# A graph layer with an expert layer: the bias of the first 20 products added by GpSimd to the copied rows

### What does this kernel compute?

```python
xn = layernorm(x)                                    # x: 625 x 512 f32
H_all = einsum('rod,nd->rno', W_rel, xn) + b_rel[:, None, :]   # 16 x 625 x 512
msg_to_heads = H_all[rel, tails]                     # 10625 edges
msg_to_tails = H_all[rel + R, heads]
agg = segment_sum(msg_to_heads, heads) + segment_sum(msg_to_tails, tails)
x = x + relu(xn @ W_self.T + b_self + agg)
x = x + moe_ffn(layernorm(x))                        # 16 experts, top 2, 512 -> 1024 -> 512
```

### Which lines change?

The bias of products 0 to 19 (four relations) is no longer a 13th matmul. A transfer of SyncE repeats the four biases over 125 partitions into the last four of the ten gather buffers, which are free until the gathers begin. In the loop GpSimd waits for each copied product, adds the bias in place in `h_sb`, and the store waits for GpSimd and not for ScalarE. The wait for the bias parts moves from product 0 to the first `mark`. Products 20 to 79 keep the matmul.

```diff
+ADDED = 4 * T
+            bias_rows = rows_sb[0:TP, ROWS - ADDED // T:ROWS]
 def store(i):
-    sp.wait_ge(h_taken, i + 1)
+    sp.wait_ge(h_added if i < ADDED else h_taken, i + 1)
...
     w_load(0)
     w_load(1)
+    sp.dma_start(bias_rows, b_rel[0:ADDED // T].unsqueeze(0).to_broadcast([TP, ADDED // T, D])).then_inc(bias_rows_loaded, 16)
...
 # on GpSimd, before the gathers
+    pool.wait_ge(bias_rows_loaded, 16)
+    for i in range(ADDED):
+        pool.wait_ge(h_taken, i + 1)
+        q.tensor_tensor(h_sb[:, i % OUTS], h_sb[:, i % OUTS], bias_rows[:, i // T], ALU.add).then_inc(h_added, 1)
+    pool.wait_ge(h_added, ADDED)
     pool.wait_ge(spare_cleared, 64)
...
 # on TensorE, product(i)
-        m.matmul(o, xt_lo[:, dc, at], wt_hi_sb[:, 1 - j % 2, dc], start=False, stop=False)
-    if i == 0:
-        pe.wait_ge(bias_ready, 1)
-    bias(o, j, True).then_inc(h_full, 1)
+        last = m.matmul(o, xt_lo[:, dc, at], wt_hi_sb[:, 1 - j % 2, dc], start=False, stop=(i < ADDED and dc == KC - 1))
+    if i >= ADDED:
+        last = bias(o, j, True)
+    last.then_inc(h_full, 1)
 def mark(t):
     if t == 0:
+        pe.wait_ge(bias_ready, 1)
```

More of the change, by code:

```diff
@@ L136, in build @@
         scale2_ready, xn_hi_ready = sem("scale2_ready"), sem("xn_hi_ready")
-        up_loaded, gate_hi, last_hot_ready, self_done = sem("up_loaded"), sem("gate_hi"), sem("last_hot_ready"), sem("self_done")
+        up_loaded, gate_hi, last_hot_ready, self_done, bias_rows_loaded, h_added = sem("up_loaded"), sem("gate_hi"), sem("last_hot_ready"), sem("self_done"), sem("bias_rows_loaded"), sem("h_added")
         x2_full, x2_copied, logits_full = sem("x2_full"), sem("x2_copied"), sem("logits_full")
         round_sems = range(steps.num, logits_full.num + 1)
-        assert len(round_sems) == 52 + OUTS
+        assert len(round_sems) == 54 + OUTS
         ln2_stored, gap_ready, exp_ready = sem("ln2_stored"), sem("gap_ready"), sem("exp_ready")
```

### Where does the old version spend its time?

How to read it: one execution, slowest core, us unless ns; L and a number is a source line. 1 busy time by engine, 2 the same in 40 slices (tenths; PEclk the granted TensorE clock), 3 DMA queues, 4 the chain that set the end, 5 groups by cost and what they waited for, 6 DMA issues and landing times. The chain is left out here.

```text
span 745.7 us, 10723 instructions
## 1 busy us (share of the span) xinstructions
PE 710.1 (95%) x3282; PEld 560.5 (75%) x3282; DVE 625.9 (84%) x1289; ACT 452.7 (61%) x639; POOL 310.1 (42%) x279
## 2 busy tenths in 40 slices
PE   5999999999999999999998699999999999999993
PEld 4877776777766777777765588888888888888882
DVE  8888978998989676776776899999998899999970
ACT  3433255553555556655546488877877888888851
POOL 3000067851778577887772033322232223333201
PEclk9999999999999999999999799999999999999998
DMA  7336488873888788887767889999999999999922
GB/s 216 105 126 239 138 267 302 280 234 124 270 278 282 245 266 265 296 289 237 210 199 252 311 325 355 394 402 392 396 363 394 378 374 366 380 386 387 351 86 28
DMA packets 52131, 208.55 MB, mean 280 GB/s; under 512 B 9497, under 2 KB 9894, under 8 KB 36854
## 3 DMA queue, kind: packets, MB, share of 16 engines
q1 hardware_dynamic: 32694, 149.65, 53.3%
q0 software_dynamic: 19392, 58.35, 27.3%
HBM read 180.17 MB, written 27.80 MB: 279 GB/s over the span
## 5 line engine op out<-in xcount | busy, mean ns | idle before, releaser
L387 POOL DMA_INDIRECT rows_sb<-h_dram,row_of x190 | 216.0, 1137 | 172.3 <-DVE row_of L535 86.9
L545 DVE TENSOR_TENSOR rows_lo<-rows_sb,rows_hi 128x512 fp32r<-128x512 f32 x175 | 119.8, 685 | 50.2 <-ACT rows_hi L674 49.8
L668 ACT COPY h_whole<-p_h 125x512 f32<-125x512 f32 x80 | 46.9, 587 | 150.3 <-PE p_h L792 150.3
L804 PE MATMUL p_h<-g_hi_sb,xt_hi_whole 128*125 128x512 f32 x320 | 128.7, 402 | 0.0
L805 PE MATMUL p_h<-g_lo_sb,xt_hi_whole 128*125 128x512 f32 x320 | 127.3, 398 | 0.0
L806 PE MATMUL p_h<-g_hi_sb,xt_lo_whole 128*125 128x512 f32 x320 | 127.1, 397 | 0.0
L674 ACT CAST rows_hi<-rows_sb 128x512 fp32r<-128x512 f32 x175 | 99.9, 622 | 26.1 <-DMA rows_sb<-h_dram,row_of 23.7
L1160 POOL DMA_INDIRECT tokens<-token_dram,rows_of_tokens x15 | 21.6, 1441 | 172.1 <-ACT rows_of_tokens L1443 131.2
L1208 DVE TENSOR_TENSOR u_lo_sb<-stage_up,u_hi_sb 128x2048 fp32r<-128x2048 f32 x34 | 76.4, 2286 | 0.9
L1208 DVE TENSOR_TENSOR d_lo_sb<-stage_down,d_hi_sb 128x2048 fp32r<-128x2048 f32 x32 | 71.8, 2286 | 4.1 <-ACT d_hi_sb L1428 4.1
L835 PE MATMUL p_sum<-rows_hi,seg_hot 128*125 128x512 f32 x175 | 71.8, 410 | 3.2 <-DVE rows_lo L545 2.9
(11 more groups left out here) (284 smaller groups left out, 1357.6 us busy)
## 6 DMA issues: line engine op xcount, KB each, us to landing
stage_up<-in_L_ffn_up_w SPq DMA_DIRECT2D x34, 1024.0 KB, 7.9
stage_gate<-in_L_ffn_gate_w SPq DMA_DIRECT2D x32, 1024.0 KB, 8.5
stage_down<-in_L_ffn_down_w SPq DMA_DIRECT2D x32, 1024.0 KB, 7.5
h_dram<-h_whole SPq DMA_DIRECT2D x80, 224.0 KB
stage_up<-in_L_gnn_W_rel SPq DMA_DIRECT2D x16, 1024.0 KB, 8.2
rows_sb<-h_dram,row_of POOLq DMA_INDIRECT x190, 4.9
h_dram<-h_whole SPq DMA_DIRECT2D x80, 26.0 KB
stage_gate<-in_L_ffn_down_w SPq DMA_DIRECT2D x2, 1024.0 KB, 11.1
```

Source lines behind the costliest of these rows:

```text
L387: q.indirect_dma_start(rows_sb[:, b % ROWS], None, h_dram[0:1 + made(n) * TP], bass.IndirectOffsetOnAxis(ap=row_of[:, b:b + 1].bitcast(U32 ...
L545: v.tensor_tensor(rows_lo[:, b % PARTS], rows_sb[:, b % ROWS], rows_hi[:, b % PARTS].bitcast(F32), ALU.subtract).then_inc(part_lo, 1)
L668: s.copy(h_sb[:, i % OUTS], p_h[0:TP, i % 2]).then_inc(h_taken, 1)
L804: m.matmul(o, xt_hi[:, dc, at], wt_hi_sb[:, 1 - j % 2, dc], start=(dc == 0), stop=False)
```

### What were the times without the change?

| | |
|---|---|
| time, median of 3 runs | 747.29 us (746.43 to 750.59) |
| the profiled execution | 747.44 us, its span 745.7 us |
| busy over the span | PE 95%, DVE 84%, ACT 61%, POOL 42% |
| busy in 30 to 90 us, mean of ten-us stretches | PE 10.00, DVE 9.01, ACT 3.25, POOL 0.00 of 10 |
| granted TensorE clock in 20 to 190 us | 1.00 |
| one low part of a quarter of a relation's weights (DVE, line 489) | 689 ns, 22 in 40 to 150 us |
| gather of one block (POOL, line 387), idle before the first | 86.9 us, until DVE wrote the list (line 535) |

### What was expected?

TensorE never rests in the first 20 products; with the adds, VectorE was to set the pace of products 4 to 19. Full hold: 747.3 + 13 - 1 = 759 us; less for VectorE's idle time, 757 us, between 743.5 and 765.

### Did it help?

Slower: a run takes 1.7% more time than it did.

The changed kernel takes 761.59 us (median of 10 runs, 759.48 to 765.19) against 748.95 us of the kernel before in the same measurements: a ratio of 1.0171, 95% interval 1.0144 to 1.0197. It is slower by 12.6 us. The profiled execution took 763.7 us and its span is 761.9 us, 16.2 us longer than before's. The two profiled executions lie 3.6 us further apart than the medians, so delays read from them are larger than 12.6 us by about as much.

The account below looks back on a forecast made before the run.

Parts of the forecast that it names:

- The matmuls give 0.23 us each, 4.6 us in all: TensorE's stream, first 20 products: each bias matmul taken out saves 0.23 us, 20 of them 4.6 us.
- VectorE decides whether that arrives: First 20 products: VectorE, close behind TensorE, settles whether the 4.6 us saved on TensorE shows in the time.
- A product costs VectorE 3.19 us of a period of 3.47: VectorE per product: one-hot pairs 2.64 us plus weight parts 0.55 us, leaving slack of about 0.28 us.
- The add takes 1.1 us, twice a fill of 512 columns: GpSimd's bias add: estimated at twice a 0.53 us fill, about 1.1 us, its own time off the path.
- VectorE is held for an add's length: VectorE beside GpSimd's adds: instructions wait while an add runs, so a product costs it 3.19 + 1.1 = 4.3 us.
- 1 us back in the first four products: Products without list columns, before product 4: they give back about 1 us.
- 13 us longer for products 4 to 19: The 16 products with list columns: TensorE's period follows VectorE's, 16 x (4.3 - 3.47) = 13 us longer.
- 757 us: Whole kernel: the predicted time, below the full hold's 759 us as some holds fall into VectorE's idle time.
- The period of each product grows evenly: Products 4 to 19: TensorE's period follows VectorE's cost per product, 4.3 us in place of 3.47.
- The first gathers move by a microsecond or two by themselves: Start of the gathers: the end of the adds moves the first ones by a microsecond or two.
- VectorE's idle time swallows part of the holds: VectorE during the adds: some holds fall into its idle time, so 757 us is predicted and not 759.

### Why was the prediction right: VectorE is held during the adds?

The cause of the loss is that VectorE's one-hots and weight parts are held while GpSimd adds. With the 20 adds put beside the kernel before, in the change's form but with nobody using their results, the matmuls kept and nothing else changed, the kernel took 761.5 us, 1.0185 times before's time; the changed kernel takes 1.0171 times. In the changed kernel VectorE's busy time until it reads the first edge list rose from 63.3 to 81.7 us for the same instructions, and the list was read at 109.6 us and no longer at 94.2.

Point by point:

- **The matmuls give 0.23 us each, 4.6 us in all.** Right. With the adds left out and the matmuls still gone, the last product came 4.1 us earlier, and the kernel took 742.97 us, a ratio of 0.9921 (its expert layer gets other tokens, which may have a part in that).
- **VectorE decides whether that arrives.** Right. With the adds in place, one matmul put back in 19 of the products left the time as it was (762.38 us), and so did three, 13.1 us of work for TensorE (761.83 us).
- **A product costs VectorE 3.19 us of a period of 3.47.** Close. It was summed from 5.5 pairs of one-hots a product; 85 pairs in 16 products are 5.3, and VectorE's busy time before was 3.12 us a product.
- **The add takes 1.1 us, twice a fill of 512 columns.** Too small: 1.29 us undisturbed, 1.44 in the mean. Its own time was off the path, as forecast: the last add ended at 103.8 us, before the list was read, and with results that nobody used the adds cost as much.
- **VectorE is held for an add's length.** Right in kind. For the 16 adds from product 4 on, 17.6 us were forecast (16 x 1.1), and VectorE's busy time there rose by 15.4. Over all 20 adds it rose by 18.4 us, 0.92 us for each. A one-hot of 0.24 us took 1.29 us, 1.05 us of it a hold. The Trainium skill, "SBUF — State Buffer", section "SBUF: two separate sides", calls the port pair that the two engines share an exclusive lock that the first to start keeps for its whole instruction. The adds agree with that: in the kernel with the unused adds a one-hot started at 72.88 us beside an add that ran from 72.81 to 74.16, and the next instruction started only at 74.13.
- **1 us back in the first four products.** This is the step that failed. Holds were put at nothing there, since these products have no list columns, and VectorE was held by 3.0 us all the same. Its four weight parts in front of the low part of the fifth token tile took 4.58 us where they had taken 2.50. TensorE waited 3.43 us for that low part, and then ran some nine matmuls at about half the clock. Product 3 came 0.8 us early, but product 4 came 4.2 us late: 5.2 us off the forecast.
- **13 us longer for products 4 to 19.** From product 4 to product 20 the delay grew by 13.6 us, but that it meets the 13 so closely is in part luck. VectorE's share is 11.3 us: 15.4 us of holds, of which 4.2 went into its idle time. The other 2.3 us arose in product 20, which ran at half the clock, and 2.0 came back by product 28. 15.8 us stayed at the last product of the profiled execution.
- **757 us.** Measured were 761.6. Of the 4.6 us between them, 1.7 are the kernel before itself, which took 748.95 us in these measurements and not 747.3. The forecast loss was 9.7 us, the measured one 12.6. The forecast took 2 us off for VectorE's idle time, but the 3.47 - 3.19 us of slack in each product was already in its 13 us, so that idle time was counted twice. Without it the forecast loss would have been 12 us, close because holds too long from product 4 on and none in the first four products made up for each other.
- **The period of each product grows evenly.** Wrong in form. TensorE stood still three times, for 3.4, 2.9 and 3.4 us, with small waits of 0.4 to 0.7 us between; behind each stall came a stretch at a granted clock of 0.50 to 0.57. That is what the profile shows most plainly, and it isn't the main cause: until the list was read, VectorE was idle for only 3.9 us, so no more than that of its delay can be waiting for a slow TensorE, against 18.4 us of holds. With three more matmuls in 19 products the clock was 1.00 from 40 to 100 us, and the time was the same, with 13.1 us more of work.
- **The first gathers move by a microsecond or two by themselves.** Not seen. They moved with the list, by 15.6 us. The first gather started 1.2 us after the list in the changed kernel (110.86 after 109.63 us) and 1.1 before (95.29 after 94.15).
- **VectorE's idle time swallows part of the holds.** Right, but a small part: of 6.9 us of idle time until the list, 3.9 were left, so 18.4 us of holds made the list 15.4 us late. With adds over half the columns the holds were 7.6 us, the idle time fell to 1.3 us, and the time was 749.64 us, 1.0018 times before's.

Left open is what the falls of the clock cost by themselves. The kernels with three matmuls and with one put back read the list 2.7 and 3.3 us earlier than the changed kernel and lost that again by product 28; in the trace with one matmul put back, ScalarE waited up to 3.5 us for gathered rows there.

### What carries over to other kernels?

Before work moves to an idle GpSimd, ask what VectorE does at that moment: 20 adds whose own time was off the critical path cost 12.6 us against the kernel before, and some 19 us against the same kernel without them (742.97 us). Price such a move by what it holds of VectorE, less the idle time of VectorE that takes it up. Here each add of 1.29 us held 0.92 us, 18.4 us in all, and of 6.9 us of idle time only 3.0 took up any, so the list was read 15.4 us late. Adds over half the columns brought the loss from 1.7% to 0.2%. Put in the GpSimd instruction alone, with a result that nobody uses, and the price shows before the rest is built.

### What did the runs show of the hardware?

- A fill by GpSimd of 1.39 us beside the same one-hots cost nothing (748.18 us, ratio 1.0001), an add of 1.29 us held them. VectorE's records still ended with the fill, up to 1.39 us for an instruction of 0.25, while its starts kept 0.48 us for a pair. The Trainium skill, "SBUF — State Buffer", section "SBUF: two separate sides", has any GpSimd instruction that starts first block a VectorE instruction in a two-port mode. The runs agree for adds that read; if the one-hots run in such a mode, which no row tells, they don't agree for fills that only write. Whether it is the reading or something else in an add that holds VectorE, no run separates.
- Not every VectorE instruction is held. A weight part (two inputs in SBUF) took 1.71 us beside an add and 0.69 beside a fill, 0.69 alone. A reduction that reads TensorE's sums took 1.47 us beside an add of 1.28 us, as long as without one (in the kernel with three more matmuls).
- An add of 125x512 took GpSimd 1.04 us when both inputs were the same tile and 1.27 to 1.30 us when they were two tiles and the sum went into one of them. With such adds put beside the kernel before, their results unused, it took 755.69 us with the first form and 761.50 us with the second. Which of the two (one address read twice, or the place of the result) shortens it was not tried.
- Neither engine always wins: where one-hots of VectorE were already under way, the add itself grew to 1.61 us, and to 2.01 at most in the changed kernel, where a weight part of 0.68 us came first too.
